# Heads unrolled in full, weight chunks in seven batches, and a new TensorE order from the last heads to the shared expert

**Profile.** One profiled execution on the slowest core, in us unless ns is written; L12 is line 12 of the kernel. 1 busy time (PEld: TensorE's weight loads), 2 busy tenths in 40 slices (PEclk: granted clock), 3 DMA queues, 4 the chain that ended last, 5 costly groups with the idle time before them and its releaser, 6 DMA issues.

```text
span 2033.8 us, 45792 instructions
## 1 busy us (share of the span) xinstructions
PE 1873.6 (92%) x13346; PEld 1302.6 (64%) x13346; DVE 1484.6 (73%) x3274; ACT 1353.2 (67%) x1970; POOL 1005.8 (49%) x1544
## 2 busy tenths in 40 slices
PE   6689999999999999999999999999999988778996
PEld 3356667666766666667676676677666755555663
DVE  4578877888778878887788788877887766764333
ACT  4577777777777777777777777777777755433331
POOL 3256554565456544655466446554656555513002
PEclk8899999999999999999999999999999989899998
DMA  5379999999999999999999999999999999975112
GB/s 182 108 160 233 207 188 217 224 217 196 222 209 223 180 226 217 227 178 236 192 237 196 202 222 224 197 213 212 230 217 170 234 221 221 215 189 230 53 49 89
DMA packets 929599, 399.73 MB, mean 197 GB/s; under 512 B 874928, under 2 KB 902720, under 8 KB 928192
## 3 DMA queue, kind: packets, MB, share of 16 engines
q1 hardware_dynamic: 919168, 364.18, 86.5%
q0 software_dynamic: 10176, 32.51, 5.5%
HBM read 153.30 MB, written 25.20 MB: 88 GB/s over the span
## 4 chain that ended last, share of the span: by engine, by line
PE 75%; issue 7%; SPq 6%; DVE 6%; DMA 2%; ACT 2%; POOL 2%; DVEq 0%; POOLq 0%; ACTq 0%
PE bank L349 16%; PE bank L350 15%; PE bank L351 15%; PE score_banks L349 8%; PE score_banks L351 8%; PE score_banks L350 8%; SPq L511 3%; SPq L505 2%; DVE sp L1448 2%; PE bank L903 1%; DMA rk_bcast<-keys_inverse_norms 1%; POOL pq_lo L677 1%; DVE ht_lo L1632 1%; DVE ssc L1365 1%; PE bank L1034 1%
## 5 line engine op out<-in xcount | busy, mean ns | idle before, releaser
L1448 DVE CUSTOM_DVE_ANT_0 sp<-score_banks,rk_bcast 128x802 f32<-128x802 f32 (+1 forms) x512 | 507.2, 991 | 267.2 <-PE score_banks L351 227.9
L677 POOL TENSOR_TENSOR pq_lo<-sp,pq_hi 128x1601 f16<-128x1601 f32 x128 | 414.8, 3241 | 535.4 <-ACT pq_hi L1198 535.4
L349 PE MATMUL bank<-pt_hi,ctx_hi 128*128 128x256 f16 (+1 forms) x1664 | 456.6, 274 | 25.3 <-issue 25.3
L351 PE MATMUL bank<-pt_hi,ctx_lo 128*128 128x256 f16 (+1 forms) x1664 | 456.2, 274 | 0.0
L350 PE MATMUL bank<-pt_lo,ctx_hi 128*128 128x256 f16 (+1 forms) x1664 | 456.1, 274 | 0.0
L1198 ACT ACTIVATE pq_hi<-sp 128x1601 f16<-128x1601 f32 x256 | 393.4, 1537 | 90.2 <-DMA pt_lo<-pq_lo 89.3
L1191 ACT ACTIVATE sp<-sp,nbias,rq 128x1601 f32<-128x1601 f32 x256 | 439.6, 1717 | 7.4 <-DVE nbias L1458 5.2
L1141 ACT ACTIVATE k_sq<-bank 128x512 f32<-128x512 f32 (+1 forms) x416 | 248.0, 597 | 293.6 <-PE bank L351 263.9
L349 PE MATMUL score_banks<-ctxt_hi,qp_hi 128*128 128x401 f16 (+1 forms) x1024 | 344.6, 337 | 52.4 <-DVE mx L1448 45.8
L350 PE MATMUL score_banks<-ctxt_lo,qp_hi 128*128 128x401 f16 (+1 forms) x1024 | 343.2, 335 | 0.0
L351 PE MATMUL score_banks<-ctxt_hi,qp_lo 128*128 128x401 f16 (+1 forms) x1024 | 343.1, 335 | 0.0
(11 more groups left out here) (277 smaller groups left out, 3155.1 us busy)
## 6 DMA issues: line engine op xcount, KB each, us to landing
rk_bcast<-keys_inverse_norms SPq DMA_DIRECT2D x128, 800.5 KB, 5.6
split_weights<-w POOLq DMA_DIRECT2D x54, 256.0 KB, 5.3
w<-split_weights SPq DMA_DIRECT2D x8, 1536.0 KB, 17.0
w_f<-_L_ffn_gate_up_proj_dram POOLq DMA_DIRECT2D x32, 256.0 KB, 5.9
ctx_f<-in_ctx_dram SPq DMA_DIRECT2D x8, 768.0 KB
pt_hi<-pq_hi SPq DMA_TRANSPOSE x256, 5.7
pt_lo<-pq_lo SPq DMA_TRANSPOSE x256, 5.1
w_f<-in_L_ffn_down_proj_dram POOLq DMA_DIRECT2D x16, 256.0 KB, 6.7
```

Source lines behind the costliest of these rows:

```text
L349: pe.matmul(ps, lhs[0], rhs[0], start=start, stop=False)
L351: return pe.matmul(ps, lhs[1], rhs[0], start=False, stop=stop)
L677: pool.tensor_tensor(pq_lo[0][:, 0:KV], SP[u][0][:, :], pq_hi[0][:, 0:KV], ALU.subtract).then_inc(s_lo0, 1)
L1448: dve.tensor_tensor_reduce(two(SP[u][q]), ps, two(RK[u]), 1.0, NEG, ALU.mult, ALU.max, mx2[:, q, j % 2:j % 2 + 1]).then_inc(s_scd, 1)
```

**Old kernel.**

| | us |
|---|---|
| time before, median of 3 runs | 2036.5 (2035.79 to 2042.57) |
| the profiled execution's own time | 2035.38 |
| its span in the profile | 2033.8 |
| TensorE matmul busy | 1873.6 (92%) |
| VectorE busy | 1484.6 (73%) |
| ScalarE busy | 1353.2 (67%) |
| GpSimd busy | 1005.8 (49%) |

**Computes.**

```python
def rmsnorm(x, g, eps):
    return x * jax.lax.rsqrt(jnp.mean(jnp.square(x), axis=-1, keepdims=True) + eps) * g

def attention(x, ctx, Wq, Wk, Wv, Wo, gq, gk):
    q = rmsnorm((x @ Wq).reshape(B, Sq, H, D), gq)
    k = rmsnorm((ctx @ Wk).reshape(B, Skv, H, D), gk)
    v = (ctx @ Wv).reshape(B, Skv, H, D)
    attn = jax.nn.softmax(jnp.einsum('bqhd,bkhd->bhqk', q, k) / np.sqrt(D), axis=-1)
    return jnp.einsum('bhqk,bkhd->bqhd', attn, v).reshape(B, Sq, H * D) @ Wo

def ffn(x, router_w, gate_up_proj, down_proj, shared_gate_w, shared_up_w, shared_down_w):
    logits = x @ router_w.T                      # top-1 of 8 experts
    scores = sigmoid(logits at the chosen expert, -inf elsewhere)
    xr = x[None] * scores.T[:, :, None]
    gate, up = jnp.split(jnp.einsum('etd,edf->etf', xr, gate_up_proj), 2, axis=-1)
    routed = jnp.einsum('etf,efd->etd', up * silu(gate), down_proj).sum(axis=0)
    shared = silu(x @ shared_gate_w) * (x @ shared_up_w) @ shared_down_w
    return shared + routed

x = x + jnp.tanh(g_xattn) * attention(layernorm(x), ctx, ...)
x = x + jnp.tanh(g_ffn) * ffn(layernorm(x), ...)
```

**Patch.** All 128 heads are written out, with no loop. The 54 chunks go 8 to a batch, so that all are done in batch 6 and none is left for batch 7; the shared expert's weights are loaded at the end of batch 7. At the end of the heads TensorE's order is new: the first seven token transposes, which stood before the products of head 126, now stand three behind the products of head 126 and four behind those of head 127, in other banks; the gate and up products of the first shared tile go between them, and the logits of 14 of the 16 tiles behind them. The logits of the last two tiles stay behind shared tile 1, and the ranks come after tile 2 instead of 3. Near the end the routed results of tiles 0 to 11 are added beside shared tiles 12 to 14, those of tiles 12 to 15 before the last shared tile's own sum, and the output goes out in 5 transfers instead of 16. At the start the halves of the first context are split two periods earlier, and before the second half of the query weights instead of after it; the load of the second context moves from period -3 to -1, and its first transpose from period 0 to 1.

```diff
--- before.py
+++ after.py
...
     NS = NT + E - 1
-    LOGITS_AFTER, RANKS_AFTER = 1, 3
...
                   (0, 0, 3), (0, 1, 2), (0, 2, 3), (0, 3, 2)]
-    SECOND_KEYS = ["", "", "K0 K1", "K2 K3", ""]
...
         for slot in range(5):
-            for step in (SECOND_KEYS if n == 1 else RING[n])[slot].split():
...
         X_BANK = bank[7]
+        TOKEN_BANKS, EARLY_LOGITS = bank[3:5], bank[5]
...
@@ -444,14 +447,9 @@
             c0, cn = HALVES[j % 2]
             return s_banks[:, j % 2:j % 2 + 2, 0:cn], slice(c0, c0 + 2 * cn), cn
 
-        def periods(pairs, period):
-
-            for n in range(-3, 3):
-                period(n // H, n % H)
-            with pairs as j:
-                for n in range(3, 2 * H + 3):
-                    period(Batch(j, n // H), n % H)
-            for n in range(H * (B - 2) + 3, B * H + 3):
+        def periods(period):
+
+            for n in range(-3, B * H + 3):
                 period(n // H, n % H)
 
...
                         f(*at(b, h, -1), q)
-                if h == LOAD_AT and prepares(b + 2):
...
@@ -567,13 +565,12 @@
             def load_router():
                 sp.wait_ge(q_ps, B * H)
                 sp.dma_start(rw, router_w).then_inc(f_small, 16)
-            periods(sp.Fori(0, B // 2 - 1), period)
+                sp.wait_ge(w_stored, 16 * (E + 1) * CHUNKS)
+                sp.dma_start(wsh[:, :, :].rearrange("p s c -> p (s c)"), w16_rows[:, E, :]).then_inc(f_w0, 16)
 
             w16_rows = w16_dram.rearrange("(e p) c -> p e c", p=P)
-
-
-            sp.wait_ge(w_stored, 16 * (E + 1) * CHUNKS)
-            sp.dma_start(wsh[:, :, :].rearrange("p s c -> p (s c)"), w16_rows[:, E, :]).then_inc(f_w0, 16)
+            periods(period)
+
             sp.wait_ge(s_acc, B * H + 1)
             with sp.Fori(0, E) as e:
...
                 tile_io(j, j % 4, more=j + 4 < NS)
-            with sp.Fori(0, NT) as t:
-                sp.wait_ge(f_done, t + 1)
-                sp.dma_start(out.rearrange("b (t p) m -> p (b t) m", p=P)[:, ds(t, 1), :], x_all[:, ds(t, 1), :]
-                             ).then_inc(st, 16)
-            sp.wait_ge(st, 16 * NT)
+            parts = [slice(0, 4), slice(4, 8), slice(8, 12), slice(12, NT - 1), slice(NT - 1, NT)]
+            for part in parts:
+                if part.stop < NT:
+                    sp.wait_ge(f_done, part.stop)
+                else:
+                    sp.wait_ge(f_acc, NT + NS + 1)
+                sp.dma_start(out.rearrange("b (t p) m -> p (b t) m", p=P)[:, part, :], x_all[:, part, :]).then_inc(st, 16)
+            sp.wait_ge(st, 16 * len(parts))
 
 
...
 
-                if prepares(b) and 3 <= h < 3 + CHUNKS:
-                    one = b if type(b) is int else b * 1
-                    w = gate_up[ds(one, 1)]
-                    return (one, h - 3, b * CHUNKS + h - 3), (w[:, :, 0:FF], w[:, :, FF:F2], down[ds(one, 1)])
-                if is_batch(b, B - 1) and 3 + CHUNKS <= h < 3 + 2 * CHUNKS:
-                    return (E, h - 3 - CHUNKS, b * CHUNKS + h - 3), (sh_gate, sh_up, sh_down)
-                return None
+                n = b * PER_BATCH + h - 3
+                if not (prepares(b) and 3 <= h < 3 + PER_BATCH and n < (E + 1) * CHUNKS):
+                    return None
+                e, c = n // CHUNKS, n % CHUNKS
+                if e == E:
+                    return (E, c, n), (sh_gate, sh_up, sh_down)
+                return (e, c, n), (gate_up[ds(e, 1)][:, :, 0:FF], gate_up[ds(e, 1)][:, :, FF:F2], down[ds(e, 1)])
 
             def period(b, h):
                 if there(b, h):
...
                     for i, k in enumerate(SPLIT_AT):
                         ctx_low(0, i, k)
+                    split_wq(1)
                 if is_batch(b, 0) and h == 0:
                     key_norms(0, 1)
 
             token_roots(0)
             split_wq(0)
             key_norms(0, 0)
-            periods(pool.Fori(0, B // 2 - 1), period)
+            periods(period)
 
             pool.wait_ge(f_zero, 16)
...
@@ -971,21 +971,25 @@
                         ring(EARLY[i])
                     elif kind in "CKJXR":
                         ring(use_of(b + 1, kind, h, i))
-                    if step == "V" and is_batch(b, B) and h == 0:
-                        for g in range(NT // 2 - 1):
-                            token_t(g, bank[g % 2])
                 if is_batch(b, -1) and h < H - 1:
                     value_out_weights(*((0, 4) if h == H - 3 else (4, 8)))
-
-            periods(pe.Fori(0, B // 2 - 1), period)
-
-
-            def logits():
+                if is_batch(b, B) and h < 2:
+                    for g in TOKENS_T[h]:
+                        token_t(g, TOKEN_BANKS[g % 2])
+                    if h == 0:
+                        pe.wait_ge(f_w0, 16)
+                        pe.wait_ge(f_tlo, 5)
+                        for half in range(2):
+                            gate_or_up("shared", half, E, 0, 0, 0)
+                    else:
+                        pe.wait_ge(f_tlo, NT // 2 + 3)
+                        logits(range(NT - QT), EARLY_LOGITS)
+
+            def logits(tiles, ps):
                 pe.wait_ge(f_rtc, 1)
-                pe.wait_ge(f_tlo, NT // 2 + 4)
-                for t in range(NT):
+                for t in tiles:
                     for k in range(KT):
-                        m = splits3(pe, logit_ps[:, t * E:(t + 1) * E], (xt_hi[:, t, k, :], xt_lo[:, t, k, :]),
+                        m = splits3(pe, ps[:, t * E:(t + 1) * E], (xt_hi[:, t, k, :], xt_lo[:, t, k, :]),
                                     (rwt_hi[:, k, :], rwt_lo[:, k, :]), start=(k == 0), stop=(k == KT - 1))
                 m.then_inc(f_lg, 1)
 
...
             def mid_t(i, u):
                 pe.wait_ge(f_h, i + 3)
                 pe.wait_ge(f_hlo, i + 1)
+                if among_first(i, 2) and i == 1:
+                    pe.wait_ge(f_lg_early, 1)
                 for f in range(FTT):
                     m = pe.transpose(bank[4 + u][:, f * P:(f + 1) * P], hmid[:, u, f * P:(f + 1) * P], ident[:, :])
                 m.then_inc(f_ht, 1)
...
             def shared(count, first, i0, p0):
                 kind = "shared"
-                for half in range(2):
+                for half in range(2 if first else 0):
                     gate_or_up(kind, half, E, i0, first, p0)
                 pre = 4 if first == 0 else 0
                 for t in range(pre):
@@ -1084,7 +1090,8 @@
                         pe.wait_ge(s_acc, B * H + 1)
                         token_t(NT // 2 - 1, X_BANK)
                     if t == LOGITS_AFTER:
-                        logits()
+                        pe.wait_ge(f_tlo, NT // 2 + 4)
+                        logits(range(NT - QT, NT), logit_ps)
                     if t == RANKS_AFTER:
                         ranks()
...
@@ -1095,8 +1102,7 @@
                 for t in range(2 * full, count):
                     tile(kind, i0 + t, first + t, (t + p0) % 2, E, E if t + 1 < count else None)
 
-            pe.wait_ge(f_w0, 16)
-            pe.wait_ge(f_tlo, NT // 2 + 3)
+            periods(period)
             shared(FIRST, 0, 0, 0)
             e = owners_of_tiles()
             pe.wait_ge(f_w1, 16 * E)
...
-                if is_batch(b, -1) and h == H - 1:
+                if is_batch(b, -1) and h == H - 3:
                     for k in SPLIT_AT:
                         ctx_high(0, k)
-                if is_batch(b, B) and h == 0:
-                    for g in range(NT // 2 - 1):
-                        token_hi(g, bank[g % 2])
-
-            periods(act.Fori(0, B // 2 - 1), period)
-
+                if is_batch(b, B) and h < 2:
+                    for g in TOKENS_T[h]:
+                        token_hi(g, TOKEN_BANKS[g % 2])
+                    if h == 1:
+                        silu_of(0, 0)
 
             def silu_of(i, u):
                 act.wait_ge(f_g, i + 1)
...
                     sorted_hi(1, 1)
-                silu_of(i0, p0)
+                if kind == "routed" or first:
+                    silu_of(i0, p0)
...
@@ -1529,13 +1536,13 @@
                     value_out_rest(*((0, 4) if h == H - 3 else (4, 8)))
                 if is_batch(b, B - 1):
                     last_batch(h)
-                if is_batch(b, B) and h == 0:
-                    router_split()
-                    for g in range(NT // 2 - 1):
-                        token_lo(g, bank[g % 2])
-
-            periods(dve.Fori(0, B // 2 - 1), period)
-
+                if is_batch(b, B) and h < 2:
+                    if h == 0:
+                        router_split()
+                    for g in TOKENS_T[h]:
+                        token_lo(g, TOKEN_BANKS[g % 2])
+                    if h == 1:
+                        mid(0, 0)
 
...
 
-                dve.wait_ge(f_lg, 1)
+                dve.wait_ge(f_lg, 2)
+                dve.wait_ge(f_lg_early, 1)
                 per_tile = lambda a: a.rearrange("p (t a) -> p t a", a=1).broadcast_to([P, NT, E])
```

(50 more changed lines are left out.)

**After the run.** Faster: a run takes 3.2% less time than it did.

The changed kernel takes 1975.15 us (median of 4 runs, 1969.09 to 1976.89) where the kernel before takes 2037.62 us (2035.79 to 2042.57) beside it: a ratio of 0.9684, 95% interval 0.9657 to 0.9712. The profiled execution has a span of 1973.1 us.

A forecast was written before the change was run, and what follows sets the result against it. TensorE was taken to set the pace in the middle batches, with DMA and transposes on SyncE's queue holding up batch 7. Terms 15 - 5 + 7 + 3 + 6 + 6 = 32 us gave 2004 us, 8 in 10 between 1983 and 2025.

The forecast's parts named there:

- chunks out of batch 7: Batch 7: without the 12 weight chunks' DMA, TensorE regains part of its middle-batch share; 15 us counted off 160 us.
- the same chunks in the middle: Six middle batches: 4 us more DMA each, where TensorE has little to spare; 5 us charged in all.
- loop written out: Looped heads: writing them out takes at most the 14.4 us TensorE spent on issue in 1200 us; 7 us counted.
- start: Kernel start: splitting the context lies in the chain and moves ahead of the other work; 3 us gained.
- from the last heads to the routed tiles: After the last heads: gate, up, 14 tiles of logits and token transposes fill gaps where TensorE waits; 6 us gained.
- end: Kernel end: one addition and one small transfer left after the last product, instead of ten additions and stores; 6 us gained.
- first estimate of 26: Batch 7: 160 us would shrink by about 26 if TensorE came back to its share in the middle.
- The feared case: Middle batches already DMA-limited: moved chunks cost more than batch 7 gives, written-out heads nothing; about 2045 us; slower by over 0.3%: 0.05.

**Why the prediction was wrong: right direction, terms too small.**

The time fell from 2037.6 to 1975.2 us, 62 us, where 32 were forecast (2004 us, at lowest 1983). No single cause made it. The largest was the weight chunks' leaving batch 7, the last batch of heads: with 12 chunks put back into batch 7 of the changed kernel it took 1998.0 us, 23 us more. Then come the start (12 us), the end (11 us) and the loop (9 us). The steps of the forecast that failed are three sizes: the chunks (15 us, measured 25), the start (3 us, measured 12) and the end (6 us, measured 11). In the table, "measured" compares the means of the stretches over all profiles that do one thing or the other in them; single profiles of the same stretch differ by up to 11 us.

| term | forecast | measured, us |
|---|---|---|
| chunks out of batch 7 | -15 | -25 (199.3 in three profiles, 174.5 in four) |
| the same chunks in the middle | +5 | +5, not clear of the spread (1484.9 in six, 1479.4 to 1490.6, against 1480.1 in one) |
| loop written out | -7 | -9 (1480.1 in one against 1489.2 in one) |
| start | -3 | -12 (77.0 in five, against 89.4 in three) |
| from the last heads to the routed tiles | -6 | -4 (90.0 in five, against 94.2 in three) |
| end | -6 | -11 (7.8 in five, against 18.4 in three) |
| sum | -32 | -56, of the 62 by the times |

The whole times divide the gain otherwise. Writing out the heads alone took 18 us off, the chunks 8 to a batch on top of that 11, and the rest of the change 32. So by these runs the chunks are worth 11 us in all and not 25 - 5, and the loop 18 and not 9; the intervals are wide enough for both (the chunks' step by anything from 0 to 25 us), and the order of these two is not settled by them. That the chunks in batch 7 cost more than the 15 us forecast rests on the run that put them back and on the stretch itself.

- **Chunks out of batch 7 (forecast 15, measured 25): the mechanism was right, the size was cut for a false reason.** The forecast had worked out 26 us from TensorE's idle time and 24 from the chunks' DMA share, and then went down to 15 since the transposes' own queue already showed 100.1% busy. The changed kernel shows 107.4% on that queue, and eleven of its 15 heads there take 10.7 to 11.3 us. That share counts the time of packets under way, and it was no capacity here. That the first estimate of 26 came out so near is in part luck: it supposed that only idle time goes, and down to what the middle batches have. Idle time fell by some 18 us and TensorE still stands idle for 13.6 of 175.6 us, 8% against 3% in the middle; the other 7 us are matmuls that took less time, at a mean granted clock of 0.96 where it was 0.92. Extra traffic of like size that no engine waits for made the changed kernel 13.8 us slower, so contention of the transfers does harm. How much of the cost is GpSimd's own waiting and splitting stays open: nearly nothing by the ratios of the times, 9 of 23 us by their medians, and 10 of 18 us by TensorE's idle time.
- **Chunks in the middle (forecast a cost of 5, measured about 5):** not contradicted, and not shown: a single profile without the extra chunks lies inside the spread of the six with them. The feared case, in which the middle batches lose all that batch 7 gains, did not come: the median head takes 12.94 us there with six chunks a batch or with eight.
- **Start (forecast 3, measured 12): the row was read as its own duration.** The chain showed the split of the first context for 2.03 us, and the forecast counted that and a little more. What mattered was who waited for it. SyncE's queue stood at the load of the second context, which needs the buffer that the split reads; behind it in the same queue stood the store and the broadcast of the keys' norms, which need neither, and the first score needs them. The norms were ready at 55.5 us; their store and broadcast went out at 82.5 and 86.7 us, and go at 57.8 and 59.9 us now. With the load alone moved the first score came at 76.5 us, with the split alone moved at 74.4: each removes the obstacle; before, it came at 91.7.
- **End (forecast 6, measured 11): the stores were a chain of their own.** The forecast charged the sums behind the last product and only a part of the 7.7 us that followed the last sum, as nine sums fewer are 4.7 us of its 6. Sixteen transfers went out of a loop, one for each pass, 0.88 us apart by the trace's issue times, so twelve of them from 2022.0 to 2031.7 us took longer than the ten sums. Now the sums end 0.6 us after the last product instead of 5.3, and the span ends 2.1 us after the last sum instead of 7.7: 4.7 and 5.6 us. This is read from the traces; no run changed the stores alone.
- **Loop (forecast 7, measured 9):** about right by the stretch. Written out alone, the heads brought 2018.0 us against 2036.2, and the stretch that was a loop fell by 9.1 us. The heads with the two jumps back took 5.2 us less, which is the part that is shown. Why the whole time fell by 18 us then is not settled: the rest lies in code that this edit leaves alone.
- **From the last heads to the tiles (forecast 6, measured 4): the row was misread, and the sum came near it by luck.** The forecast took the 4.1 us of the last tokens' normalization on VectorE as time in which TensorE waits. TensorE was multiplying through most of it and waited 1.9 us. That wait has not gone: it stands in front of the first shared tile's last product now, with 2.0 us. Of the 4 us measured, some 2 are other idle time of TensorE and some 2 are matmuls that took less time.

So the errors were of size and mostly one way: three of six terms were set at 0.6 or less of what they gave.

**What to carry to other kernels.**

When a stretch is held up by DMA, size the gain by the idle time of the engine that would set the pace without it, and do not cut it for a queue that shows 100% busy; look at the granted clock of the stretch too, since matmuls that run faster are a part of the gain. When an instruction in the chain stands ahead of a queue, look at what is queued behind it without needing it: the gain is the wait of that, and here either moving the wait's cause earlier or the load later gave it all. At the end count the stores as a chain: their number times the distance between two issues.

**What the runs showed of the hardware.**

A jump back of the loop stopped TensorE for 2.2 to 2.3 us and ScalarE for 3.1 to 3.2 us at once, twice in the run, in a kernel whose pass is some 420 us long. TensorE's mean granted clock in batch 7 (1.00 is 2.4 GHz all the time, 0.50 the lower level, 1.2 GHz) was 0.92 to 0.94 in the three profiles with chunks there and 0.96 to 0.99 in the five without, and the same matmuls kept it busy 165.9 to 168.9 us and 157.6 to 162.2 us. The issue of one transpose of the high halves kept SyncE's queue for a median of 2.6 us in batch 7 of the kernel before and for 1.5 us in the changed kernel, while issue to landing hardly moved (6.1 and 5.7 us). But with the chunks once more in batch 7 it was 1.5 us too, though batch 7 took 199.9 us, so the contention need not show in the issuing.
